# Order of the Sync queue's DMAs in a fused cross-attention kernel, and a gather cut into four batches

## The chip, the core and the metric

One core of one Trainium2 chip runs the whole program. The metric is the device time of one execution in microseconds (us). TensorE (PE, with its weight loads as PEld), VectorE (DVE), ScalarE (ACT), GpSimd (POOL) and SyncE (SP) each run their own list of instructions in order and meet at semaphores. All DMAs of this kernel are issued by SP, one after the other, on one hardware queue that 16 DMA engines serve.

## The reference

Two transformer layers over 8 batches of 100 query rows and a context of 361 rows, 512 columns wide. Layer L0 holds two cross-attentions of 16 heads with head size 128, each with one extra key and value that are learned, and a feed-forward block; layer L1 holds a cross-attention of 16 heads with head size 32 and a feed-forward block. The change touches the two attentions of L0 alone:

```python
qh = layer_norm(x) @ wq + bq                        # (b, 100, 16, 128)
kh = concat(ctx @ wk + bk, bias_k)                  # 361 keys and one extra key
vh = concat(ctx @ wv + bv, bias_v)
w  = softmax(qh . kh / sqrt(128))                   # (b, 16, 100, 362)
x  = x + (w . vh) @ wo + bo                         # twice, then feed-forward, then L1
```

## The kernel before

Every f32 matrix product runs as three TensorE passes over a high and a low part of each operand: ScalarE writes the high part, and VectorE or GpSimd subtracts it from the source for the low part.

**Folding.** L0 never forms keys and values. The queries are multiplied with `wk` first (`fold`), so the logits are taken straight against the transposed context `ctxT`; and the probabilities are multiplied with the natural context `ctxN` (`value_sums`), whose result is multiplied with `wv` (`values`) and then `wo` (`project`).

**Groups.** The 16 heads go in groups of 5, 5 and 6, over two halves of four batches and two attentions: 12 groups G (0 to 11; groups 2, 5, 8 and 11 have 6 heads). A group has two phases. In the *projection phase* the jobs q, v, k and o run over weight tiles of 128x512: v and o still belong to the group before, q and k to this one. A tile is loaded by SP into one of three `stage` buffers (`load_jobs`); the load of a tile waits until the tile three places earlier has been split (`w_ready`). In the *attention phase* the rows of heads x queries are cut into tiles, 4 a batch of 125 rows with 5 heads, 5 a batch of 120 rows with 6. With n tiles a batch, the loop over steps i takes at each step the logits of tile i, the transposes of tile i-2 and, n+2 steps behind the first tile of a batch, the value sums of one of the four chunks c of `ctxN` (128 columns each).

**The natural context.** `ctxN` has one buffer for each chunk. The load of chunk c for batch b (`load_ctxN`, L707) waits until the sum of batch b-1 over that chunk has ended; ScalarE splits it two steps later (`natural_high`), in its program order between the copies that empty the logits' and sums' banks; then GpSimd (batches 0 to 2) or VectorE (batch 3) makes the low part (`natural_low`), and the sums of batch b over the chunk may start.

**The extra key's probability.** VectorE copies column 0 of each probability tile to `p0_col` (L1842). When a batch's tiles are through, SP writes its columns to DRAM, one 4-byte element after the other (`save_p0`, L714), and a batch later reads them back as a row spread over all 128 partitions (`spread_p0`, L723, 250 or 300 KB). VectorE uses the rows in the next projection phase. In the profile these are `p_rows<-p_col` and `p_all<-p_rows`.

**The extra key's logits.** They come out of the projection phase as 12 rows, are written to DRAM (`save_e`, L731) and gathered back with one row of the tile on each partition (`load_e`, L742: two DMAs, 125x16 or 120x20 elements of 4 bytes, each element apart). VectorE adds the two halves for the whole group (`extra_add`, L1804), and copies a column into the bank ahead of each logits tile (`put_extra`, L1818).

**What sets the order.** Each engine's list is written out by hand. SP's stands at the end of the `sync` block: inside the projection loop `load_jobs`, `save_e` and `load_e`; inside the attention loop, step by step, `load_ctxT` for the batch after next, `save_p0`, `spread_p0`, then `load_ctxN`. SP waits in that order: what stands behind a wait on SP is not issued, and what is issued is served behind what was issued before it.

Of the kernel before, what the change touches and what calls it, by code (L numbers as in the profile page):

```python
# [6 lines left out]
ALU = mybir.AluOpType  # L7
# [7 lines left out]
NB = BATCH // 2  # L15
ROWS = NB * LQ
# [17 lines left out]
NG = 12  # L34
# [39 lines left out]
def heads(G):  # L74

    return GROUP_HEADS[G % 3] if 0 <= G < NG else 0
# [6 lines left out]
def tile_rows(G):  # L83
    return TILE_ROWS[heads(G)]


def tiles_of(G):

    return heads(G) * LQ // tile_rows(G)
# [81 lines left out]
def group_steps(G):  # L171
    return sum_step(G, NB - 1, DC - 1, passes(G) - 1) + 1
# [91 lines left out]
def build(nc, T, out):  # L264
# [13 lines left out]
    with ExitStack() as ctx:  # L278
# [28 lines left out]
        e_part = sb("e_part", [P, 2, 20], F32)  # L307
# [52 lines left out]
        def sem(name):  # L360
            return ctx.enter_context(nc.semaphore(name))
# [16 lines left out]
        S.e_mm = sem("e_mm")  # L378
        S.e_copied = sem("e_copied")
        S.e_out = sem("e_out")  # L380
        S.e_in = sem("e_in")
        S.e_ready = sem("e_ready")
        S.e_put = sem("e_put")
        S.oc_mm = sem("oc_mm")
# [281 lines left out]
        def _(sp):  # L666
# [59 lines left out]
            def save_e(G):  # L726

                n = heads(G)
                sp.wait_ge(S.e_copied, G + 1)
                for k in range(2):  # L730
                    sp.dma_start(e_dram[G, k, 0:n * ROWS].rearrange("(b h q) -> h b q", b=NB, h=n),  # L731
                                 e_rows[k * MAXH:k * MAXH + n, :].rearrange("h (b q) -> h b q", b=NB))\
                        .then_inc(S.e_out, 16)

            def load_e(G):

                size = tile_rows(G)
                sp.wait_ge(S.e_out, 32 * (G + 1))
                if G:
                    sp.wait_ge(S.e_ready, G)  # L740
                for k in range(2):
                    sp.dma_start(e_part[0:size, k, 0:NB * tiles_of(G)],  # L742
                                 e_dram[G, k, 0:heads(G) * ROWS].rearrange("(t r) -> r t", r=size),
                                 allow_slow_non_contiguous=True)\
                        .then_inc(S.e_in, 16)

            def save_q(Q):
                half, j = divmod(Q, 4)
# [80 lines left out]
            for G in range(NG + 1):  # L829
                if G == NG:  # L830
                    spread_p0(G - 1, NB - 1)
                for j in range(FIRST_JOB[G], FIRST_JOB[G + 1]):
                    load_jobs(j + 1 + MS + STAGE)
                    if 0 < G < NG and j - FIRST_JOB[G] == 2:
                        spread_p0(G - 1, NB - 1)
                    if G < NG and j - FIRST_JOB[G] == heads(G) + 1:
                        save_e(G)
                    if G < NG and j - FIRST_JOB[G] == heads(G) + 3:
                        load_e(G)
                    if G == 0 and j == 5:  # L840
                        sp.dma_start(xT[:, 1], T["x"][1]).then_inc(S.x_in[1], 16)
                if G == NG:
                    break
                n = tiles_of(G)
                for i in range(group_steps(G)):
                    if G in RAW_GROUPS and i in (0, 1):
                        save_ctxT(NB * G + i)
                    if G in RAW_GROUPS and i in (2 * n, 3 * n):
                        save_ctxT(NB * G + i // n)
                    if i < NB * n and i % n == n - 1:  # L850
                        if i // n < NB - 1:
                            load_ctxT(NB * G + i // n + 2)
                        save_p0(G, i // n)
                        if i // n > 0:
                            spread_p0(G, i // n - 1)
                    for b, c, k in sums_at(G, i):
                        if k == passes(G) - 1 and b < NB - 1:
                            load_ctxN(G, b + 1, c)
                        elif k == passes(G) - 1 and G < NG - 1:
                            load_ctxN(G + 1, 0, c)  # L860
                    if i == group_steps(G) - 4:
                        load_ctxT(NB * G + NB + 1)
            for F in range(NF):
                if F == NF - 1:
                    save_k(0)
# [859 lines left out]
        def _(dve):  # L1725
# [71 lines left out]
                dve.wait_ge(S.proj_hi, PROJ_HIGH[PROJ_AT[key]])  # L1797
                rest(qu_head(1, c, h), by_batch(proj_bank(key)), qu_head(0, c, h)).then_inc(S.proj_done, 1)

            def extra_add(G):  # L1800

                n, size = NB * tiles_of(G), tile_rows(G)
                dve.wait_ge(S.e_in, 32 * (G + 1))
                nc.vector.tensor_tensor(e_col[0:size, 0:n], e_part[0:size, 0, 0:n], e_part[0:size, 1, 0:n], ALU.add)\  # L1804
                    .then_inc(S.e_ready, 1)

            def put_extra(n):

                G = TILES[n][0]
                size, at = tile_rows(G), n - TILE[G, 0, 0]  # L1810
                dve.wait_ge(S.e_ready, G + 1)
                if n < 2:
                    dve.wait_ge(S.s_mm, n + 1)
                elif at < 2:
                    dve.wait_ge(S.proj_mm, proj_after(G))
                else:
                    dve.wait_ge(S.nm_ready, n - 1)
                nc.vector.tensor_copy(bank[2 + n % 2][0:size, 1:2], e_col[0:size, at:at + 1]).then_inc(S.e_put, 1)  # L1818
# [174 lines left out]
            for G in range(NG + 1):  # L1993
                k = 0
                late = None
                for kind, g, h in PROJ[G]:
                    if G == NG and (kind, h) == ("o", MAXH - 1):
                        gelu_low(0)
                    if kind == "q":
                        query_low(g, h)  # L2000
                    elif kind == "k":
                        for c in range(DC):
                            fold_low(g, h, c)
                    elif kind == "v":
                        value_add(g, h)
                    if late is not None:
                        value_low(*late)
                        late = None
                    if kind == "v":
                        if PROJ[G][PROJ[G].index((kind, g, h)) + 1][0] == "k":  # L2010
                            late = (g, h)
                        else:
                            value_low(g, h)
                    if (kind, h) == ("o", heads(G - 1) - 1):
                        if G < NG:
                            extra_add(G)
# [9 lines left out]
                    break  # L2026
                first, n = TILE[G, 0, 0], NB * tiles_of(G)
                if G == 0:
                    extra_add(G)
                    put_extra(first)  # L2030
                for i in range(group_steps(G)):
                    if i < n:
                        maximum(first + i)
                    if G == 0 and i == 0:
                        put_extra(first + 1)
                    if i + 2 < n:
                        put_extra(first + i + 2)
                    if LAG <= i < n + LAG:
                        turned_low(first + i - LAG)
# [152 lines left out]
```

## Time and profile before

| | us |
|---|---|
| median of three runs | 2299.52 (2296.36 to 2306.69) |
| the profiled execution | 2293.59 |
| its span, first to last instruction | 2291.8 |
| TensorE busy in it | 2137.0 (93%) |
| TensorE not busy | 154.8 (2291.8 - 2137.0) |
| mean granted TensorE clock | 0.971 of full |

Reading it: TensorE is the busy engine by far (VectorE 57%, ScalarE 49%, GpSimd 37%), so time is won or lost in the 154.8 us in which it stands still, and in how fast it is clocked. The 12 groups take the span's first 1626 us; the feed-forward blocks and L1 the rest. "DMA share" in the views below is the mean busy share of the 16 DMA engines.

### The profile page before, as it was taken

How to read it: one execution, taken by the hardware profiler on the slowest of the kernel's cores; microseconds unless marked ns; L12 is line 12 of the kernel's file. 1: busy time of each engine (PE TensorE's matmuls, PEld its weight loads, DVE VectorE, ACT ScalarE, POOL GpSimd, SP SyncE). 2: the span in 40 equal slices, each digit the busy share in tenths (PEclk: the TensorE clock that was granted, in tenths of full speed). 3: DMA queues.
4: the chain of work that ended last, by engine and by line, in shares of the span. 5: the costliest groups of instructions: out<-in, count | busy, mean ns of one | idle time of the engine just before them, and what ended most of it. 6: DMA issues, size and time to landing. Idle time of an engine off the chain costs nothing.

```text
span 2291.8 us, 34450 instructions
## 1 busy us (share of the span) xinstructions
PE 2137.0 (93%) x11876; PEld 2004.6 (87%) x11876; DVE 1312.3 (57%) x3230; ACT 1117.3 (49%) x2520; POOL 844.0 (37%) x770
## 2 busy tenths in 40 slices
PE   6999998999999999999999999999899989898999
PEld 5889898988989889898998989899899878786999
DVE  5647475564647646464664646476354487668341
ACT  5444445444444544443453444355365476557464
POOL 4133342523335243343523434252356411022355
PEclk9999999999999999999999999999999999999899
DMA  4745444374453545445454545534353565755243
GB/s 145 200 116 144 112 121 66 112 205 111 130 131 100 102 115 145 108 124 131 104 99 114 145 111 130 126 110 98 99 153 109 161 179 160 203 147 144 70 123 115
DMA packets 231410, 293.32 MB, mean 128 GB/s; under 512 B 112456, under 2 KB 157640, under 8 KB 231240
## 3 DMA queue, kind: packets, MB, share of 16 engines
q1 hardware_dynamic: 231240, 291.14, 49.0%
q8 instruction: 97, 1.59, 0.3%
q14 instruction: 73, 0.60, 0.1%
HBM read 258.84 MB, written 28.95 MB: 126 GB/s over the span
## 4 chain that ended last, share of the span: by engine, by line
PE 67%; DMA 11%; ACT 8%; DVE 6%; issue 3%; POOL 3%; SPq 2%; ACTq 0%; POOLq 0%; DVEq 0%
PE bank L1027 62%; DMA ctxN_raw<-in_ctx 7%; PE bank L1136 2%; DMA k<-k_parts 2%; DMA stage<-in_wk 2%; POOL mring L939 1%; ACT QU L1438 1%; DVE QU L1731 1%; PE bank L1101 1%; ACT mring L1438 1%; ACT prob L1554 1%; ACT pT L1438 1%; POOL ctxN L984 1%; PE bank L1307 1%; DVE prob L1918 1%
## 5 line engine op out<-in xcount | busy, mean ns | idle before, releaser
L939 POOL TENSOR_TENSOR mring<-stage,mring 128x512 fp32r<-128x512 f32 x389 | 513.7, 1326 | 345.9 <-ACT mring L1438 330.5
L1027 PE MATMUL bank<-pT,ctxN 128*128 128x500 f32 (+3 forms) x2304 | 492.7, 366 | 58.0 <-DVE ctxN L1731 28.2
L1731 DVE TENSOR_TENSOR QU<-bank,QU 128x400 fp32r<-128x400 f32 (+2 forms) x512 | 275.8, 570 | 369.6 <-ACT QU L1438 368.4
L1027 PEld LDWEIGHTS bank<-pT,ctxN 128*128 128x128 f32 (+1 forms) x2304 | 390.4, 199 | 108.7 <-DVE ctxN L1731 32.6
L1027 PE MATMUL bank<-ctxT,QU 128*125 128x362 f32 (+1 forms) x2496 | 455.7, 333 | 11.8 <-DVE ctxT L1731 6.3
L1027 PEld LDWEIGHTS bank<-ctxT,QU 128*125 128x125 f32 (+1 forms) x2496 | 418.4, 186 | 23.1 <-issue 8.4
L984 POOL TENSOR_TENSOR ctxN<-ctxN_raw,ctxN 128x384 fp32r<-128x384 f32 x144 | 147.1, 1031 | 552.7 <-ACT ctxN L1438 552.7
L1027 PE MATMUL bank<-hT,mring 128*128 128x400 f32 x1656 | 327.9, 350 | 11.1 <-ACT hT L1438 6.7
L1027 PEld LDWEIGHTS bank<-hT,mring 128*128 128x128 f32 x1656 | 306.4, 191 | 20.0 <-issue 7.3
L1438 ACT ACTIVATE QU<-bank 128x400 fp32r<-128x400 f32 (+2 forms) x512 | 238.6, 500 | 159.9 <-PE bank L1027 157.1
L1438 ACT ACTIVATE pT<-bank 128x375 fp32r<-128x375 f32 (+2 forms) x336 | 152.4, 454 | 237.1 <-PE bank L1136 213.1
L937 POOL TENSOR_SCALAR mring<-stage 128x512 fp32r<-128x512 f32 x141 | 99.4, 705 | 333.7 <-PE bank L1027 315.7
L1488 ACT ACTIVATE prob<-prob,stat 125x362 f32<-125x362 f32 (+1 forms) x208 | 123.6, 594 | 123.3 <-DVE prob L1826 123.3
L1731 DVE TENSOR_TENSOR pT<-bank,pT 128x375 fp32r<-128x375 f32 (+2 forms) x336 | 170.9, 509 | 16.0 <-ACT pT L1438 13.9
L1438 ACT ACTIVATE mring<-stage 128x512 fp32r<-128x512 f32 x248 | 151.6, 625 | 33.6 <-DMA stage<-in_wk 23.0
L1027 PE MATMUL bank<-QU,mring 128*128 128x400 f32 x768 | 153.4, 349 | 13.1 <-DVE QU L1731 12.1
L1438 ACT ACTIVATE ctxN<-ctxN_raw 128x384 fp32r<-128x384 f32 x192 | 98.5, 517 | 121.7 <-DMA ctxN_raw<-in_ctx 121.5
L1027 PEld LDWEIGHTS bank<-QU,mring 128*128 128x128 f32 x768 | 141.7, 191 | 17.8 <-issue 15.7
L1826 DVE TENSOR_SCALAR_CACHE_REDUCE prob<-bank 125x362 f32<-125x362 f32 (+1 forms) x208 | 110.6, 532 | 78.0 <-PE bank L1027 74.5
L1027 PE MATMUL bank<-v_parts,mring 128*128 128x400 f32 x768 | 149.8, 343 | 2.2 <-DVE v_parts L1727 2.2
L1027 PE MATMUL bank<-qT,mring 128*128 128x400 f32 x768 | 150.6, 345 | 0.6 <-DVE tmp L1862 0.2
L1027 PE MATMUL bank<-part,mring 128*128 128x400 f32 x756 | 147.3, 343 | 2.5 <-POOL mring L939 2.1
(110 smaller groups left out, 2703.6 us busy)
## 6 DMA issues: line engine op xcount, KB each, us to landing
ctxT<-c_parts SPq DMA_DIRECT2D x96, 724.0 KB, 5.7
ctxN_raw<-in_ctx SPq DMA_DIRECT2D x192, 192.0 KB, 2.9
k<-k_parts SPq DMA_DIRECT2D x96, 181.0 KB, 3.6
stage<-in_wq SPq DMA_DIRECT2D x64, 256.0 KB, 2.6
stage<-in_wk SPq DMA_DIRECT2D x64, 256.0 KB, 2.7
stage<-in_wv SPq DMA_DIRECT2D x64, 256.0 KB, 2.6
stage<-in_wo SPq DMA_DIRECT2D x64, 256.0 KB, 2.6
stage<-in_fa SPq DMA_DIRECT2D x64, 256.0 KB, 2.6
```

The lines of the kernel that those rows point to most:

```text
L937: nc.gpsimd.tensor_scalar(hi, src, 1.0, 1.0, ALU.mult, ALU.mult).then_inc(S.w_hi, 1)
L939: nc.gpsimd.tensor_tensor(lo, src, f32(hi), ALU.subtract).then_inc(S.w_ready, 1)
L984: nc.gpsimd.tensor_tensor(ctxN[:, c, 1, :], ctxN_raw[:, c, 1, :], f32(ctxN[:, c, 0, :]), ALU.subtract)\
L1027: mm = pe.matmul(dst, parts_l[a], parts_r[b], start=first and k == 0, stop=last and k == len(order) - 1)
L1101: mm = pe.matmul(bank[E_BANK][0:2 * MAXH, 0:ROWS].rearrange("p (b n) -> p b n", b=NB), extra_strip(G, h), q_head(p_, h), start=h == 0 and ...
L1136: mm = pe.transpose(bank[T_BANK[n % 2]][:, t * size:(t + 1) * size], prob[0:size, n % PB, t * P:(t + 1) * P], ident[0:size, 0:size])
L1307: mm = pe.transpose(bank[T1_BANK[u % 2]][:, t * LQ:(t + 1) * LQ], prob1[0:LQ, u % PB, t * P:(t + 1) * P], ident[0:LQ, 0:LQ])
L1438: return nc.scalar.activation(dst, src, ACT.Identity, bias=bias)
L1488: nc.scalar.activation(x, x, ACT.Exp, scale=-1.0, bias=nmax[0:size, k:k + 1], accum_out=denom[0:size, k:k + 1]).then_inc(S.exp_ready, 1)
L1554: nc.scalar.activation(x, x, ACT.Exp, scale=-1.0, bias=nmax[0:LQ, k:k + 1], accum_out=denom[0:LQ, k:k + 1]).then_inc(S.exp1_ready, 1)
L1731: return nc.vector.tensor_tensor(dst, src, f32(hi), ALU.subtract)
L1826: nc.vector.tensor_scalar(prob[0:size, k, 0:LT], bank[2 + n % 2][0:size, 1:LT + 1], -SCALE0, None, ALU.mult, ALU.min, accum_out=nmax[0:siz ...
```

## The change

Three things move, all of them on SP's list or hang from it; TensorE's, ScalarE's and GpSimd's lists stay as they are.

1. In the attention loop `load_ctxN` now stands ahead of the rest of its step, `load_ctxT` behind it (the last one of a group behind all of the group's steps), and `save_p0` with `spread_p0` come one to two steps later: at steps i with i % n == 1, so right behind a batch's chunk 3.
2. `load_e` gathers one batch at a time: four pairs of DMAs of 125x4 (or 120x5) elements, each behind a different weight tile. Each batch has its semaphore, and VectorE's `extra_add` runs four times a group, three of them inside the attention loop, at i + 2 a multiple of n.
3. In group 0 `save_e` stands one job earlier and the first `load_e` two jobs earlier.

```diff
-            def load_e(G):
-                size = tile_rows(G)
+            def load_e(G, b):
+                size, n = tile_rows(G), tiles_of(G)
                 sp.wait_ge(S.e_out, 32 * (G + 1))
                 if G:
-                    sp.wait_ge(S.e_ready, G)
+                    sp.wait_ge(S.e_ready, NB * (G - 1) + b + 1)
                 for k in range(2):
-                    sp.dma_start(e_part[0:size, k, 0:NB * tiles_of(G)],
-                                 e_dram[G, k, 0:heads(G) * ROWS].rearrange("(t r) -> r t", r=size),
+                    sp.dma_start(e_part[0:size, k, b * n:(b + 1) * n],
+                                 e_dram[G, k, b * size * n:(b + 1) * size * n].rearrange("(t r) -> r t", r=size),
...
-                    if G < NG and j - FIRST_JOB[G] == heads(G) + 1:
-                        save_e(G)
-                    if G < NG and j - FIRST_JOB[G] == heads(G) + 3:
-                        load_e(G)
+                    if G < NG:
+                        at = j - FIRST_JOB[G] - heads(G) - (1 if G else 0)
+                        if at == 0:
+                            save_e(G)
+                        if at - (2 if G else 1) in range(NB):
+                            load_e(G, at - (2 if G else 1))
...
-                    if i < NB * n and i % n == n - 1:
-                        if i // n < NB - 1:
-                            load_ctxT(NB * G + i // n + 2)
-                        save_p0(G, i // n)
-                        if i // n > 0:
-                            spread_p0(G, i // n - 1)
                     for b, c, k in sums_at(G, i):
                         if k == passes(G) - 1 and b < NB - 1:
                             load_ctxN(G, b + 1, c)
                         elif k == passes(G) - 1 and G < NG - 1:
                             load_ctxN(G + 1, 0, c)
-                    if i == group_steps(G) - 4:
-                        load_ctxT(NB * G + NB + 1)
+                    if i < NB * n - 1 and i % n == n - 1:
+                        load_ctxT(NB * G + i // n + 2)
+                    if n <= i < (NB + 1) * n and i % n == 1:
+                        save_p0(G, i // n - 1)
+                        if i // n > 1:
+                            spread_p0(G, i // n - 2)
+                load_ctxT(NB * G + NB + 1)
...
-            def extra_add(G):
+            def extra_add(G, b):
...
                     if i + 2 < n:
+                        if (i + 2) % tiles_of(G) == 0:
+                            extra_add(G, (i + 2) // tiles_of(G))
                         put_extra(first + i + 2)
```

Place one is SP's list in the second half of group 1's attention phase (5 heads), from the chunks of batch 2 on. Before:

```order
L707 DMA ctxN_raw<-in_ctx 128x384 x4
L700 DMA ctxT<-c_parts 128x1448 x2
L714 DMA p_rows<-p_col 125x4x1
L723 DMA p_all<-p_rows 128x500
L707 DMA ctxN_raw<-in_ctx 128x384 x4
L714 DMA p_rows<-p_col 125x4x1
L723 DMA p_all<-p_rows 128x500
L707 DMA ctxN_raw<-in_ctx 128x384 x4
L700 DMA ctxT<-c_parts 128x1448 x2
L707 DMA ctxN_raw<-in_ctx 128x384 x3
```

The same place in the changed kernel:

```order
L707 DMA ctxN_raw<-in_ctx 128x384 x2
L700 DMA ctxT<-c_parts 128x1448 x2
L707 DMA ctxN_raw<-in_ctx 128x384 x2
L714 DMA p_rows<-p_col 125x4x1
L723 DMA p_all<-p_rows 128x500
L707 DMA ctxN_raw<-in_ctx 128x384 x4
L714 DMA p_rows<-p_col 125x4x1
L723 DMA p_all<-p_rows 128x500
L707 DMA ctxN_raw<-in_ctx 128x384 x4
L700 DMA ctxT<-c_parts 128x1448 x2
```

Before, a run of four chunk loads reads chunk 1, 2, 3 of a batch and chunk 0 of the next, so the pair of L714 and L723 stands ahead of a chunk 1. Now the run is chunks 0 to 3 of one batch, the pair stands ahead of the next batch's chunk 0, and the last pair ahead of the next group's.

Place two is SP's list in the projection phase of group 1, around the gather `e_part<-e_rows` among the weight tiles (`stage<-in_w`). Before:

```order
L673 DMA stage<-in_wo 128x512
L673 DMA stage<-in_wv 128x512
L742 DMA e_part<-e_rows 125x16x1 x2
L673 DMA stage<-in_wk 128x512
L673 DMA stage<-in_wo 128x512
L673 DMA stage<-in_wk 128x512
```

The same place in the changed kernel:

```order
L673 DMA stage<-in_wv 128x512
L742 DMA e_part<-e_rows 125x4x1 x2
L673 DMA stage<-in_wk 128x512
L742 DMA e_part<-e_rows 125x4x1 x2
L673 DMA stage<-in_wo 128x512
L742 DMA e_part<-e_rows 125x4x1 x2
L673 DMA stage<-in_wk 128x512
L742 DMA e_part<-e_rows 125x4x1 x2
L673 DMA stage<-in_wo 128x512
```

The first pair has the place of the old one; three more follow behind the next three weight tiles, so four tiles instead of one stand behind a gather.

Place three is SP's list in group 0's projection phase (`e_rows<-e_rows` is `save_e`). Before:

```order
L673 DMA stage<-in_wq 128x512 x3
L841 DMA xT<-in_x 128x1600
L673 DMA stage<-in_wq 128x512
L731 DMA e_rows<-e_rows 5x4x100 x2
L673 DMA stage<-in_wq 128x512
L673 DMA stage<-in_wv 128x512
L742 DMA e_part<-e_rows 125x16x1 x2
L673 DMA stage<-in_wv 128x512
```

The same place in the changed kernel:

```order
L673 DMA stage<-in_wq 128x512 x3
L731 DMA e_rows<-e_rows 5x4x100 x2
L842 DMA xT<-in_x 128x1600
L673 DMA stage<-in_wq 128x512
L742 DMA e_part<-e_rows 125x4x1 x2
L673 DMA stage<-in_wq 128x512
```

The first quarter of the gather now stands two weight tiles earlier than the whole did.

## Rows read from the trace of the kernel before

**Rows 1.** TensorE's waits, whole span: who, whom; us, times, longest.

```profile
PE bank L1027 <- DVE QU L1731: 34.0, 20, 3.8
PE bank L1027 <- DVE ctxN L1731: 28.2, 8, 4.5
...
PE bank L1027 <- DVE pT L1731: 9.1, 4, 2.3
```

**Rows 2.** SP's timeline, end of group 1: start us, us, what, times.

```profile
231.61 4.70 SPq L707 DMA_DIRECT2D ctxN_raw<-in_ctx  x2
...
240.60 0.54 SPq L723 DMA_DIRECT2D p_all<-p_rows  x1
241.19 6.47 SPq L707 DMA_DIRECT2D ctxN_raw<-in_ctx  x4
```

**Rows 3.** Timeline of ScalarE, VectorE, TensorE there; in brackets: idle before.

```profile
240.34 0.59 ACT L1438 ACTIVATE QU<-bank 128x500 fp32r<-128x500 f32 x1 [0.56 <-PE bank L1027]
...
241.19 0.53 ACT L1438 ACTIVATE ctxN<-ctxN_raw 128x384 fp32r<-128x384 f32 x1
...
247.91 0.52 ACT L1438 ACTIVATE ctxN<-ctxN_raw 128x384 fp32r<-128x384 f32 x1 [4.23 <-DMA ctxN_raw<-in_ctx]
...
243.93 0.55 DVE L1731 TENSOR_TENSOR ctxN<-ctxN_raw,ctxN 128x384 fp32r<-128x384 f32 x1
...
242.76 4.54 PE L1027 MATMUL bank<-pT,ctxN 128*128 128x500 f32 x18
250.14 7.96 PE L1027 MATMUL bank<-pT,ctxN 128*128 128x500 f32 x27 [2.84 <-DVE ctxN L1731]
```

**Rows 4.** DMA from issue to landing: the 192 of L707, the 48 of L723.

```profile
DMA to landing us min/median/max: 2.3/2.9/10.2
...
DMA to landing us min/median/max: 3.2/7.2/10.8
```

**Rows 5.** TensorE's timeline, end of group 2.

```profile
396.08 8.10 PE L1027 MATMUL bank<-pT,ctxN 128*128 128x300 f32 x40 [3.07 <-DVE QU L1731]
```

**Rows 6.** TensorE's waits in sums of group 2 and of group 11.

```profile
PE bank L1027 <- DVE QU L1731: 4.4, 3, 3.1
...
PE bank L1027 <- DVE QU L1731: 6.3, 3, 3.4
```

**Rows 7.** Group 0: VectorE's timeline, then TensorE's two waits from 50 to 60.

```profile
56.87 0.17 DVE L1804 TENSOR_TENSOR e_col<-e_part 125x16 f32<-125x16 f32 x1 [6.58 <-DMA e_part<-e_rows]
...
PE bank L1027 <- DVE bank L1818: 4.1, 1, 4.1
PE bank L1027 <- DVE QU L1731: 1.3, 1, 1.3
```

**Rows 8.** Timeline around the gather of group 3: SP, ScalarE, TensorE.

```profile
434.21 3.81 SPq L742 DMA_DIRECT2D e_part<-e_rows  x2
438.06 2.64 SPq L673 DMA_DIRECT2D stage<-in_wk  x1
...
442.99 0.63 ACT L1438 ACTIVATE mring<-stage 128x512 fp32r<-128x512 f32 x1 [3.58 <-DMA stage<-in_wk]
...
444.77 3.69 PE L1027 MATMUL bank<-QU,mring 128*128 128x400 f32 x12 [2.31 <-DVE QU L1731]
```

**Rows 9.** Two windows: stretch, us, TensorE busy (instructions), clock, DMA share, GB/s.

```profile
250.97:254.38 3.41, 3.41 (x10) 0.50 0.70 285
243.20:246.61 3.41, 3.41 (x16) 1.00 0.76 57
```

**Rows 10.** Half-clock windows summed: eight after 5-head sums, five in 6-head sums, all sixteen.

```profile
sum 30.70, PE 28.73; mean PE 3.59
...
sum 37.55, PE 28.08; mean PE 5.62
...
sum 78.48, PE 67.04; mean PE 4.19
```

**Rows 11.** SP's timeline, the weight tile behind the gather of group 2 (6 heads).

```profile
288.67 1.43 SPq L673 DMA_DIRECT2D stage<-in_wk  x1
```

More of the change, by code:

```diff
@@ L380, in build @@
         S.e_out = sem("e_out")
-        S.e_in = sem("e_in")
+        S.e_in = [sem(f"e_in{b}") for b in range(NB)]
         S.e_ready = sem("e_ready")
@@ L733, in save_e @@
                         .then_inc(S.e_out, 16)
-            def load_e(G):
-                size = tile_rows(G)
+            def load_e(G, b):
+                size, n = tile_rows(G), tiles_of(G)
                 sp.wait_ge(S.e_out, 32 * (G + 1))
                 if G:
-                    sp.wait_ge(S.e_ready, G)
+                    sp.wait_ge(S.e_ready, NB * (G - 1) + b + 1)
                 for k in range(2):
-                    sp.dma_start(e_part[0:size, k, 0:NB * tiles_of(G)],
-                                 e_dram[G, k, 0:heads(G) * ROWS].rearrange("(t r) -> r t", r=size),
-                                 allow_slow_non_contiguous=True)\
-                        .then_inc(S.e_in, 16)
+                    sp.dma_start(e_part[0:size, k, b * n:(b + 1) * n],
+                                 e_dram[G, k, b * size * n:(b + 1) * size * n].rearrange("(t r) -> r t", r=size),
+                                 allow_slow_non_contiguous=True).then_inc(S.e_in[b], 16)
             def save_q(Q):
@@ L1798, in fold_low @@
                 rest(qu_head(1, c, h), by_batch(proj_bank(key)), qu_head(0, c, h)).then_inc(S.proj_done, 1)
-            def extra_add(G):
-                n, size = NB * tiles_of(G), tile_rows(G)
-                dve.wait_ge(S.e_in, 32 * (G + 1))
-                nc.vector.tensor_tensor(e_col[0:size, 0:n], e_part[0:size, 0, 0:n], e_part[0:size, 1, 0:n], ALU.add)\
+            def extra_add(G, b):
+                n, size = tiles_of(G), tile_rows(G)
+                a = slice(b * n, (b + 1) * n)
+                dve.wait_ge(S.e_in[b], 32 * (G + 1))
+                nc.vector.tensor_tensor(e_col[0:size, a], e_part[0:size, 0, a], e_part[0:size, 1, a], ALU.add)\
                     .then_inc(S.e_ready, 1)
@@ L1810, in put_extra @@
                 size, at = tile_rows(G), n - TILE[G, 0, 0]
-                dve.wait_ge(S.e_ready, G + 1)
+                dve.wait_ge(S.e_ready, NB * G + TILES[n][1] + 1)
                 if n < 2:
@@ L2015, in _ @@
                         if G < NG:
-                            extra_add(G)
+                            extra_add(G, 0)
                             put_extra(TILE[G, 0, 0])
@@ L2028, in _ @@
                 if G == 0:
-                    extra_add(G)
+                    extra_add(G, 0)
                     put_extra(first)
```

## Prediction

> **What bounds it now.** TensorE is busy for 2137.0 of 2291.8 us, so I read first what it waits for. In the attention groups three lines carry it [rows 1]: 28.2 us in 8 waits for the low part of `ctxN`, 34.0 us in 20 waits for `QU`, and 9.1 us in 4 waits for `pT`. The 8 waits are one in each 5-head group; the one to look at is group 1's. There SP issues the spread at 240.60, behind `save_p0`, and only then the loads of batch 3's chunks 1 to 3 and the next group's chunk 0 [rows 2]. ScalarE stands 4.23 us until chunk 1 has landed and splits it at 247.91; TensorE had finished at 247.30 (242.76 + 4.54) and starts the sum over that chunk at 250.14, after 2.84 us [rows 3]. Chunk 1's buffer was free at 240.3, when TensorE released the bank that ScalarE empties at 240.34 [rows 3]; a chunk load takes 2.3 us with nothing ahead of it, and a spread 7.2 by its median [rows 4]. So 4 to 5 us of queue stand between the buffer and its data.
>
> In the 6-head groups the same queue shows as waits for `QU`: ScalarE stands before a chunk's load, cannot empty the sums' bank behind it, and TensorE stands, 3.07 us at the end of group 2 [rows 5]. There are three such waits in each of four groups, 4.4 us in group 2 and 6.3 in group 11 [rows 6], 20.7 us in all. Of the 34.0, 1.3 lies in group 0 [rows 7], and 34.0 - 20.7 - 1.3 = 12.0 us is left: 7 waits in the projection phases, each behind a gather into a 5-head group. In group 3 the two gathers and the weight load behind them keep SP from 434.21 to 440.70, ScalarE gets its tile at 442.99 after 3.58 us, and TensorE loses 2.31 [rows 8].
>
> These waits also cost clock. Soon after the wait that ends at 250.14 the granted clock is 0.50 for 3.41 us (1.2 instead of 2.4 GHz), and TensorE shows 10 matmuls where an equal stretch at full clock shows 16 [rows 9]: 0.38 of the time lost by the count, 0.50 by the two levels. I take 0.44. TensorE worked 28.73 us at half clock after the 5-head waits, 28.08 in the 6-head sums, and 67.04 in all; the other 10.23 are three stretches of 3.41, two behind gathers and one in group 0 [rows 10].
>
> **The change, term by term.**
>
> *A. 5-head sums.* Chunk 1 of batch 3 can be issued at 240.3 and lands about 242.6; ScalarE's split of it is next in line near 243.7, and VectorE's subtract follows its copy of the sum before. For chunk 0, which was not late, that subtract ended at 244.48 (243.93 + 0.55), half a us before its sum began (242.76 + 4.54 / 2 = 245.03) [rows 3]. Chunks 1 to 3 have the same chain at the same pace, so the wait goes, with a margin of about 0.5 us. I leave 0.3 us a group. 28.2 - 2.4 + 0.44 x 28.73 = 38.4 us.
>
> *B. 6-head sums.* Chunk 2 of batch 3 no longer stands behind the spread, nor chunk 2 of batches 1 and 2. The 9.1 us for `pT` [rows 1] stay: VectorE makes them by its own work. I take 18.0 of 20.7. A `pT` wait of 2.3 us is as long as the gather's wait in rows 8, and two of the seven such waits brought the half clock; so I leave a stretch of 3.41 us in two of the four groups: 0.44 x (28.08 - 6.82) = 9.4. Together 27.4 us.
>
> *C. The gather.* The same elements go in four pairs. Whole, they cost the queue 6.5 us in a 5-head group (434.21 to 440.70) [rows 8]; a quarter is 1.6. The upper bound is that every pair costs TensorE what the whole does, 2.31 us [rows 8]; the lower is nothing, if the pair fits between two weight tiles. The nearest row is a 6-head gather, which held the tile behind it for 1.43 us [rows 11], with no wait on TensorE there. That is close to 1.6, so most of a pair is hidden by the three stage buffers; but four tiles in a row are late now, and each buffer's delay passes to the third tile after it. I take 0.7 of 12.0 + 0.44 x 6.82 = 15.0: 10.5 us. Ends for the sum: +15.0 and, with 0.4 us lost at each of 11 x 4 pairs, -17.6.
>
> *D. Group 0.* VectorE waits 6.58 us for the gather and TensorE 4.1 [rows 7]. A quarter, issued two tiles earlier, lands before VectorE asks; left is the order put, maximum, put behind the second logits tile, about 0.5. 4.1 - 0.5 + 0.44 x 3.41 = 5.1 us.
>
> *E. What is added.* There are 36 small additions on VectorE, 0.17 us for the 16 columns of now [rows 7]. The first of a group's three new ones falls in steps without sums, where VectorE has least room: 12 x 0.17 = 2.0 us lost; the other 24 lie in steps where it waits for TensorE anyway. Ends 0 and 36 x 0.17 = 6.1. The 72 more DMA issues stand on SP while it waits for GpSimd's splits: nothing. The last `load_ctxT` of a group stands behind all its steps; its data are wanted one batch into the next group, and the weight tile behind it is asked for three tiles ahead: nothing.
>
> *What the pair delays instead.* It is now issued behind batch 2's chunk 3 (231.61 on the old clock), one step ahead of batch 3's chunk 0 (issued by 236.0, so landed by 238.3) [rows 2, 4]. With the median of 7.2 us [rows 4] from 232.4 the spread lands at 239.6 and chunk 0 at 239.9. ScalarE took it at 241.19 [rows 3]: 1.3 us of cover. If that is gone, TensorE waits there.
>
> **Sum.** 38.4 + 27.4 + 10.5 + 5.1 - 2.0 = 79.4 us. Against the profiled execution: 2293.6 - 79.4 = 2214.2. The median of the runs is 5.9 us above that execution: 2299.5 - 79.4 = 2220.1; I say 2220. The ceiling is 28.2 + 20.7 + 12.0 + 4.1 + 0.44 x 67.04 = 94.5 us, or 2205.
>
> **Rivals.**
>
> 1. *The wait moves to chunk 0.* If the spread takes its maximum of 10.8 us [rows 4], chunk 0 of batch 3 lands at 243.5, 2.3 us late, of which 0.5 is margin: 1.8 x 8 = 14.4 us back, and half of A's clock (6.3): 2299.5 - 58.7 = 2241. Against it: the median. Chance 0.12.
>
> 2. *The gather in quarters gives nothing* and costs 0.4 us a pair: 2299.5 - 68.9 + 17.6 = 2248. Chance 0.10.
>
> 3. *Slower: every quarter costs as much as the whole.* If the price of a gather lies in its being one and not in its elements, TensorE loses 2.31 us at 44 places, 101.6 us, against 68.9 of the other terms: 2299.5 + 32.7 = 2332. It decides from 68.9 / 44 = 1.57 us a pair. Against it: the tile behind a gather is held 2.64 us in group 3 and 1.43 in group 2 [rows 8, 11], with more elements in group 2, so a gather has no fixed price. Chance 0.03. The Trainium skill speaks for it: "DMA: Bandwidth & Descriptors", section "Rules for kernel authors", wants many small transfers coalesced, since under 64 KB one pays mostly overhead; by that, some 8 KB cut into four is paid four times. The two rows just named do not agree.
>
> 4. *The clock does not come back*, since other waits keep it low: 79.4 less 12.6 + 9.4 + 2.1 + 1.5 of clock is 53.8: 2246. For it: the `pT` waits stay. Chance 0.08.
>
> 5. *The change does not do what it says:* the chunks come earlier and TensorE then waits as long for the splits. A and B fall to a third: (38.4 + 27.4) / 3 + 15.6 - 2.0 = 35.5: 2264. Against it: chunk 0's rows in A. Chance 0.05.
>
> No change at all: 0.02. My forecast: 0.60.
>
> **Range and chances.** From below the ceiling, by the runs' own spread, to past rival 2: 2200 to 2256 leaves out rivals 3 and 5 and a part of the rest. Faster by over 0.5% (about what a measurement of this kernel can tell from no change) 0.93, within 0.5% 0.03, slower 0.04.
>
> **What would show it.** TensorE's waits for `ctxN` a few us instead of 28.2; ScalarE's waits for `ctxN_raw` far smaller; the waits for `QU` in groups 2, 5, 8, 11 a few us, with `pT` still near 9.1; half-clock time in the groups under 20 us instead of 78. C is wrong if the waits for `QU` in the projection phases stay near 12 us or new ones stand behind `stage`; D if TensorE still waits over 1 us at the third logits tile. The whole is wrong if chunk 0 of batch 3 lands later than ScalarE asks for it.

## The result and the profile after

The changed kernel takes 2195.49 us (median of eight runs, 2188.52 to 2201.36) beside 2298.67 us (2294.37 to 2306.69) of the kernel before: a ratio of 0.9548, 95% interval 0.9528 to 0.9567. That is 103.2 us less, where 79.4 had been forecast, and 4.5 us under the lower end of the range. The profiled executions differ by 97.0 us (2293.59 and 2196.56), their spans by 97.2.

**Where it came from.** The twelve groups end where TensorE turns to the last `v` jobs, at 1626.32 us before and 1527.63 now. The windows of the kernel before are start, groups and rest; the columns are stretch, us, busy time (instructions) of TensorE, its weight loads, VectorE, ScalarE and GpSimd, then granted clock, DMA share, GB/s:

```profile
0.00:48.69 48.69, 34.92 (x145) 28.79 (x146) 29.89 (x53) 26.50 (x51) 22.23 (x27) 0.89 0.50 163
48.69:1626.32 1577.63, 1487.56 (x8369) 1402.05 (x8367) 914.61 (x2282) 708.44 (x1624) 578.52 (x537) 0.97 0.49 122
1626.32:2291.80 665.48, 614.56 (x3365) 573.75 (x3364) 367.81 (x897) 382.35 (x846) 243.28 (x207) 0.97 0.49 139
```

The same three of the changed kernel:

```profile
0.00:48.69 48.69, 33.54 (x146) 27.54 (x146) 31.71 (x53) 26.94 (x51) 22.51 (x27) 0.93 0.49 159
48.69:1527.63 1478.94, 1452.98 (x8367) 1378.60 (x8366) 920.10 (x2317) 708.48 (x1624) 577.28 (x536) 1.00 0.51 130
1527.63:2194.60 666.97, 615.44 (x3365) 574.42 (x3364) 367.46 (x897) 382.31 (x846) 243.30 (x207) 0.97 0.50 139
```

The groups are 98.7 us shorter, and the rest, which the change does not touch, is 1.5 longer. TensorE's idle time in the groups went from 90.1 (1577.63 - 1487.56) to 26.0 us, 64.1 less. Its busy time fell by 34.6 us with the same matmuls to do. That second part is the clock for the most part, 0.97 before and 1.00 (rounded) after; 4.5 us of it stay open (under *Not in the list* below).

TensorE's waits after, in answer to [rows 1] and [rows 7]:

```profile
PE bank L1027 <- DVE pT L1731: 9.1, 4, 2.3
...
PE bank L1027 <- DVE ctxN L1731: 1.4, 1, 1.4
PE bank L1027 <- DVE QU L1731: 1.3, 1, 1.3
...
PE bank L1027 <- DVE bank L1819: 0.5, 1, 0.5
```

Of 28.2 us for `ctxN` one wait of 1.4 is left, for chunk 3 in group 3. Of 34.0 for `QU` the 1.3 of group 0 are left. So all 20.7 of the 6-head sums and all 12.0 of the projection phases are gone. The 9.1 for `pT` stayed, as forecast.

At the end of group 1, SP's timeline of the changed kernel, in answer to [rows 2]:

```profile
222.81 9.42 SPq L707 DMA_DIRECT2D ctxN_raw<-in_ctx  x4
232.28 0.34 SPq L714 DMA_DIRECT2D p_rows<-p_col  x1
232.72 0.58 SPq L723 DMA_DIRECT2D p_all<-p_rows  x1
234.16 6.53 SPq L707 DMA_DIRECT2D ctxN_raw<-in_ctx  x4
```

The four chunks of batch 3 are issued in one run from 222.81, and the pair follows them. ScalarE, VectorE and TensorE there, in answer to [rows 3]:

```profile
228.02 0.53 ACT L1438 ACTIVATE ctxN<-ctxN_raw 128x384 fp32r<-128x384 f32 x1
230.39 0.53 ACT L1438 ACTIVATE ctxN<-ctxN_raw 128x384 fp32r<-128x384 f32 x1
...
233.13 0.55 DVE L1731 TENSOR_TENSOR ctxN<-ctxN_raw,ctxN 128x384 fp32r<-128x384 f32 x1
...
229.59 10.75 PE L1027 MATMUL bank<-pT,ctxN 128*128 128x500 f32 x45
```

No bracket follows ScalarE's splits of chunk 0 (228.02) and chunk 1 (230.39): it does not stand idle for either. VectorE's subtract for chunk 1 ends at 233.68 (233.13 + 0.55). TensorE runs 45 matmuls without a break, nine for a chunk, and chunk 1 of batch 3 is the third nine, from about 229.59 + 2 x 2.15 = 233.89. The wait is gone with a margin of 0.2 us, where the prediction had estimated half a us. ScalarE's waits for `ctxN_raw` over the whole span were 121.5 us before (us, times, longest):

```profile
ACT ctxN L1438 <- DMA ctxN_raw<-in_ctx: 121.5, 39, 7.2
```

and now, in the view of that tile (us, times):

```profile
  DMA ctxN_raw<-in_ctx: 5.6, 5
```

The gather of group 3, in answer to [rows 8], SP and then TensorE:

```profile
410.44 1.00 SPq L742 DMA_DIRECT2D e_part<-e_rows  x2
411.49 1.27 SPq L673 DMA_DIRECT2D stage<-in_wk  x1
...
413.89 1.39 SPq L673 DMA_DIRECT2D stage<-in_wo  x1
...
416.39 1.39 SPq L673 DMA_DIRECT2D stage<-in_wv  x1
417.88 0.89 SPq L742 DMA_DIRECT2D e_part<-e_rows  x2
418.81 1.45 SPq L673 DMA_DIRECT2D stage<-in_wk  x1
...
418.56 2.37 PE L1027 MATMUL bank<-QU,mring 128*128 128x400 f32 x12
420.76 2.35 PE L1027 MATMUL bank<-qT,mring 128*128 128x400 f32 x12
422.94 2.32 PE L1027 MATMUL bank<-v_parts,mring 128*128 128x400 f32 x12
```

Each of the four tiles behind a pair is held 1.27 to 1.45 us on SP, as the 1.43 of [rows 11] suggested, and TensorE has no wait there.

Half-clock time in the groups is three stretches, each behind a wait for `pT`. Their sum, in answer to [rows 10]:

```profile
sum 10.23, PE 10.22 PEld 10.22 DVE 2.66 ACT 1.26 POOL 0.00; mean PE 3.41 PEld 3.41 DVE 0.89 ACT 0.42 POOL 0.00
```

### The profile page after: what moved, and what is told of

Read it like the earlier page. It is cut to its first block, busy times and chain, and to the rows that moved or that the text cites. A ratio compares the mean times of both kernels' runs of the same rounds, so it can differ in the third digit from the quotient of the medians.

```text
span 2194.6 us, 34591 instructions
## 1 busy us (share of the span) xinstructions
PE 2102.0 (96%) x11876; PEld 1980.6 (90%) x11876; DVE 1319.3 (60%) x3266; ACT 1117.7 (51%) x2520; POOL 843.1 (38%) x770
## 4 chain that ended last, share of the span: by engine, by line
PE 79%; DVE 6%; ACT 6%; POOL 3%; DMA 3%; issue 3%; SPq 1%; ACTq 0%; POOLq 0%; DVEq 0%
PE bank L1027 74%; PE bank L1136 3%; DMA k<-k_parts 2%; POOL mring L939 1%; PE bank L1101 1%; ACT prob L1554 1%; POOL ctxN L984 1%; ACT mring L1438 1%; DVE prob L1919 1%; PE bank L1307 1%; DVE hT L1727 1%; SPq L789 1%; DVE ctxT L1731 1%; DVE QU L1731 1%; PE bank L1296 1%
## 5 line engine op out<-in xcount | busy, mean ns | idle before, releaser
L1027 PE MATMUL bank<-pT,ctxN 128*128 128x500 f32 (+3 forms) x2304 | 468.1, 354 | 10.5 <-DVE pT L1731 9.1
L1027 PEld LDWEIGHTS bank<-pT,ctxN 128*128 128x128 f32 (+1 forms) x2304 | 373.2, 191 | 53.9 <-DVE pT L1731 13.0
L1027 PEld LDWEIGHTS bank<-v_parts,mring 128*128 128x128 f32 x768 | 139.6, 188 | 3.1 <-POOL mring L939 2.8
```

The source lines that it names most:

```text
L1027: mm = pe.matmul(dst, parts_l[a], parts_r[b], start=first and k == 0, stop=last and k == len(order) - 1)
```

## The experiments

Sixteen runs in four comparisons, each beside the kernel before on the chip of that comparison (one chip inside a comparison, another in the next). Medians in us:

| kernel | comparison | time | before there | ratio, 95% interval |
|---|---|---|---|---|
| attention part alone | 1 | 2218.2 | 2314.7 | 0.958 (0.954 to 0.962) |
| gather part alone | 1 | 2296.9 | 2314.7 | 0.992 (0.990 to 0.994) |
| pair alone | 1 | 2220.7 | 2314.7 | 0.959 (0.955 to 0.963) |
| `ctxT` alone | 1 | 2338.4 | 2314.7 | 1.011 (1.005 to 1.016) |
| changed kernel | 2 | 2197.1 | 2286.2 | 0.962 (0.959 to 0.964) |
| norm moved | 2 | 2188.1 | 2286.2 | 0.959 (0.956 to 0.962) |
| waits put back | 2 | 2232.6 | 2286.2 | 0.977 (0.975 to 0.980) |
| attention part alone | 3 | 2214.6 | 2287.0 | 0.968 (0.965 to 0.971) |
| changed kernel | 3 | 2196.9 | 2287.0 | 0.961 (0.957 to 0.965) |
| pairs back to back | 3 | 2219.1 | 2287.0 | 0.971 (0.967 to 0.975) |
| norm and mean moved | 3 | 2179.8 | 2287.0 | 0.954 (0.951 to 0.957) |
| gather part alone | 4 | 2282.3 | 2296.5 | 0.993 (0.991 to 0.995) |
| changed kernel | 4 | 2199.9 | 2296.5 | 0.956 (0.953 to 0.960) |
| `ctxT` kept, rest changed | 4 | 2198.7 | 2296.5 | 0.956 (0.953 to 0.959) |

The kernel before was also run once for its trace in comparisons 2 and 4.

### Which part of the change, and which transfer

The theory: the pair of the probability columns stands ahead of the chunk loads and makes the waits in the sums; the gather is a separate cost. The rival: `ctxT`, the larger transfer ahead of the chunks, makes them.

The attention part alone is the new attention loop in the kernel before.

> The attention loop's part alone: chunk loads first, pairs and ctxT behind; the gather whole and at its old place. If the queue's order alone makes the waits in the sums, TensorE's waits for ctxN (26.8 us of 28.2) and for QU in the 6-head sums (20.7) go as in the changed kernel, with half of the 46.6 us of half-clock work (28.73 + 28.08 - 10.2): 70.8 us, so 2298.7 - 70.8 = 2228. By the prediction's terms A and B it is 65.8: 2233. If the split gather has a share in it, for instance through the place of the small additions, less than 50 us come: above 2249. The waits for QU in the projection phases (12.0 us) and for the third logits tile (4.1) stay in each case.

The gather part alone is the rest of the diff with the old attention loop.

> The gather's part alone: four pairs at four places, and group 0's earlier start; the attention loop in its old order. If quarters are hidden whole, 12.0 + 3.6 us of waits and half of 10.2 us of half-clock work go: 20.7, so 2278. By the prediction's terms C, D and E it is 15.6 - 2.0: 2285. If quarters gave nothing and cost 0.4 us each (rival 2), 5.1 - 17.6 - 2.0: 2313. TensorE's waits for ctxN (28.2) stay in each case.

The pair alone:

```diff
                     if i < NB * n and i % n == n - 1:
                         if i // n < NB - 1:
                             load_ctxT(NB * G + i // n + 2)
-                        save_p0(G, i // n)
-                        if i // n > 0:
-                            spread_p0(G, i // n - 1)
...
+                    if n <= i < (NB + 1) * n and i % n == 1:
+                        save_p0(G, i // n - 1)
+                        if i // n > 1:
+                            spread_p0(G, i // n - 2)
```

> Only the pair of the probability columns is moved behind chunk 3; ctxT stays ahead of the chunk loads and the gather whole. If the pair is what delays the chunks, the waits for ctxN go from 28.2 to about 1.4 (batch 3 has no ctxT ahead of its chunks) and 14.4 us of clock with them; of the 20.7 us in the 6-head sums, where ctxT also stands ahead of a chunk in batches 1 and 2, a half or more goes: 2298.7 - 41.2 - 10 to 29 = 2228 to 2248. If ctxT is what delays them, the waits for ctxN stay near 28 and the time near 2290.

`ctxT` alone:

```diff
-                        if i // n < NB - 1:
-                            load_ctxT(NB * G + i // n + 2)
...
-                    if i == group_steps(G) - 4:
-                        load_ctxT(NB * G + NB + 1)
+                    if i < NB * n - 1 and i % n == n - 1:
+                        load_ctxT(NB * G + i // n + 2)
+                load_ctxT(NB * G + NB + 1)
```

> Only the loads of ctxT are moved behind the chunk loads of their step; the pair stays where it was and the gather whole. If the pair delays the chunks, the waits for ctxN stay near 28 us and at most a part of the 20.7 us in the 6-head sums goes: 2284 to 2299. If ctxT delays them, most of 70 us goes: about 2230.

The pair alone gains 94.0 us and the whole attention part 96.5; that is one result within their runs. Both are more than had been expected (70.8 for the whole part). The kernel before takes 16.0 us more here than in the first measurement (2314.7 and 2298.7), with a mean granted clock of 0.962 to 0.971 in its runs; in comparison 3, where it had 2287.0 and 0.972 to 0.977, the attention part gained 72.4. In the pair's trace TensorE has no wait for `ctxN` left in the list, and 14.2 us for `QU`, near the 13.3 of the projection phases and group 0 in the kernel before (12.0 + 1.3). So the pair was the cause, and in the 6-head sums too, where only a part had been expected of it. No run moves the store without the spread. The DMA records of the kernel before point to the spread: at the end of group 1 the 4-byte packets of the store have started by 241.7 and the 128 packets of the spread end at 244.5; at the end of group 2 this is 386.8 and 393.7. `ctxT` alone makes the kernel 23.7 us slower, which had not been expected (2284 to 2299 us). TensorE's waits in its trace:

```profile
PE bank L1026 <- DVE ctxN L1730: 40.8, 8, 6.3
PE bank L1026 <- DVE QU L1730: 36.8, 22, 3.6
...
PE bank L1026 <- DMA ctxT<-c_parts: 15.0, 6, 3.4
```

The waits in the sums stay, and 15.0 us come for `ctxT` itself, which the kernel before does not have. Moved behind a chunk load that still stands behind the pair, it lands 10.5 us after its issue by the median, against 5.7 in the kernel before, and TensorE waits for it six times.

Whether `ctxT` has a share once the pair is out of the way was asked in comparison 4: the changed kernel with the loads of `ctxT` at their old places, beside the changed kernel.

> The changed kernel, as the base of the next: 2195 to 2198 as in three comparisons so far.

> The changed kernel with the loads of ctxT back at their old places, ahead of the chunk loads of their step. Moved alone, they made the kernel slower; the pair alone gained as much as the whole attention part (2220.7 against 2218.2). If the move of ctxT is worth nothing once the pair is gone, the time is within 3 us of the changed kernel. If it is needed in the 6-head groups, where ctxT stands ahead of a chunk in batches 1 and 2, some 2 to 5 us of waits for QU are back: up to 2204.

2198.7 and 2199.9: no difference. Its one wait for `ctxN` is a little longer, 4.2 us instead of 2.8 in two, and no wait for `QU` came back. Of the three edits in the attention loop, moving the pair did the work; moving `ctxT` alone did harm, and within the change it does nothing measurable.

The gather part was also taken alone. It gained 17.8 us in comparison 1, but its trace had 36.7 us of waits for `ctxN`, more than any trace before. So it was repeated beside the kernel before.

> The kernel before, for its trace beside the next one's on one chip. Its waits for ctxN were 28.2 and 27.6 us in two traces; they are the measure for the 36.7 us that the gather's part alone showed on another chip.

> The gather's part alone again. If its 36.7 us of waits for ctxN were the chip's, they lie within 2 us of those of the kernel before on this chip, and the part gains what it gains behind the other order, 17.8 us. If the split gather lengthens the waits in the sums (8 to 9 us more of them), the part alone gains less than it does behind the new order.

The waits of the gather part alone in comparison 4:

```profile
PE bank L1028 <- DVE ctxN L1732: 31.5, 8, 4.6
PE bank L1028 <- DVE QU L1732: 22.6, 11, 3.4
```

and of the kernel before there:

```profile
PE bank L1027 <- DVE QU L1731: 36.1, 20, 3.2
PE bank L1027 <- DVE ctxN L1731: 29.2, 8, 5.1
```

The waits for `ctxN` differ by 2.3 us, a little more than the 2 us set as the bound, so a small lengthening by the split gather is not excluded; the larger part of the excess in the 36.7 was probably that comparison's own, though no trace of the kernel before was taken there. The waits for `QU` fall by 13.5. The part alone gains 14.2 us, against 17.8 in comparison 1 and 17.8 behind the new order (next section), so the two parts add up to within some 4 us.

### Why the gather is hidden

The prediction had kept 30% of the gather's cost, because four late tiles in a row might pass their delay on. Two theories: the quarters are hidden because each stands behind a tile of its own; or a quarter is simply small. A kernel with all four pairs at one place tells them apart.

```diff
-                        if at - (2 if G else 1) in range(NB):
-                            load_e(G, at - (2 if G else 1))
+                        if at == (2 if G else 1):
+                            for b in range(NB):
+                                load_e(G, b)
```

> The attention loop's part alone again, beside the changed kernel on one chip, so that the difference is the gather's part on top of it. Its first trace has 14.2 us of waits for QU and 4.7 for the logits bank where the changed kernel's first trace has 1.3 and 0.5: 17.1 us of waits, and with half of the 10.2 us of half-clock work that the gather's waits had before, 22: 17 to 22 above the changed kernel. By the prediction's terms C, D and E (10.5 + 5.1 - 2.0) it would be 13.6.

> The changed kernel once more, as the base of the other three: near 2196 (2195.5 and 2197.1 so far, beside kernels before of 2298.7 and 2286.2).

> The changed kernel with its four pairs of gathers one behind the other at one place, that of the first; the same elements in the same eight transfers, group 0's start as early as now. If it is the spreading over four weight tiles that hides them, the projection phases wait again as with the whole gather: 12.0 us and some 3.4 of clock, 15 above the changed kernel. If the smaller size alone is what helps, 0 to 3 above it. If eight transfers in a row cost more than two, over 20.

The gather part on top of the attention part is worth 2214.64 - 2196.87 = 17.8 us, at the lower end of what the traces gave and above the prediction's 13.6. Back to back, 22.2 us are lost between medians and 16.6 between the traces (spans 2210.7 and 2194.1), where 15 had been expected, and over 20 if eight transfers cost more than two; the medians would be the second case, the traces the first. Its four runs spread over 15 us (2212.5 to 2227.2), the slower ones at a lower granted clock (0.982 against 0.988), and the trace is that of the fastest. So it is the spreading that hides the quarters; that eight transfers cost no more than two is shown for the traced run alone. SP, ScalarE and TensorE at the gather of group 3 in that kernel:

```profile
410.98 5.60 SPq L742 DMA_DIRECT2D e_part<-e_rows  x8
416.62 0.77 SPq L673 DMA_DIRECT2D stage<-in_wk  x1
...
419.68 0.63 ACT L1439 ACTIVATE mring<-stage 128x512 fp32r<-128x512 f32 x1 [3.47 <-DMA stage<-in_wk]
...
421.46 2.44 PE L1028 MATMUL bank<-QU,mring 128*128 128x400 f32 x12 [2.20 <-DVE QU L1732]
```

It is the picture of [rows 8] again: ScalarE waits 3.47 us for the tile (3.58 with the whole gather) and TensorE 2.20 (2.31). Eight transfers and the tile behind them hold SP for 6.41 us (410.98 to 417.39), where the two large ones and the tile held it for 6.49 (434.21 to 440.70) [rows 8]. So cutting this gather did not change its price on the queue. That the price follows the number of elements, as the prediction had it (a quarter for a quarter), holds for one shape only. The gather of group 2 has more elements (120x20 instead of 125x16, twice), and with the tile behind it [rows 11] it held SP for 3.82 us (286.28 to 290.10):

```profile
286.28 2.34 SPq L742 DMA_DIRECT2D e_part<-e_rows  x2
```

What makes the 120 rows cheaper is not shown here.

The Trainium skill, "DMA: Bandwidth & Descriptors", section "Rules for kernel authors", wants small transfers coalesced, the rule behind rival 3; the rows of 6.41 and 6.49 us do not bear that out here. The same section says that a non-contiguous last dimension becomes one descriptor per element, and the trace agrees: from 434.2 to 441.5 us the DMA records of the kernel before have 4026 packets of 4 bytes, and the gather has 4000 elements.

### What a wait costs in clock

The forecast charged the half clock with 0.44 of the work done in it. To price it with nothing else changed, 16 small copies were put on VectorE ahead of the subtract for chunk 1 of batch 3 in the eight 5-head groups of the changed kernel.

```diff
+                for _ in range(16 if c == 1 and heads(G) == 5 else 0):
+                    if delayed[0]:
+                        dve.wait_ge(S.again, delayed[0])
+                    nc.vector.tensor_copy(extra_raw[:, 0, :], extra_raw[:, 1, :]).then_inc(S.again, 1)
+                    delayed[0] += 1
                 rest(ctxN[:, c, 1, :], ctxN_raw[:, c, 1, :], ctxN[:, c, 0, :]).then_inc(S.cN_last, 1)
```

> The kernel before once more, for a trace beside the others on their chip. Four kernels ran beside a kernel before with a median of 2314.7 us, 16 above the 2298.7 of the first comparison, and the gather's part alone left 36.7 us of waits for ctxN where the first trace has 28.2. If that is the chip, this trace shows some 37 us too; if the split gather makes it, 28.

> The changed kernel once more, beside the next two. If its time no longer hangs on when chunks land, it is near 2195 whatever the kernel before takes on this chip; if a slower chip slows it likewise, the ratio is 0.955 again.

> The changed kernel with 16 small copies on VectorE, about 3 us in all, ahead of the subtract of chunk 1 of batch 3 in the eight 5-head groups, so that TensorE waits there about 2.5 to 3 us again with nothing else on the queue changed: 20 to 24 us of waits. If each wait brings half a clock over 3.6 us of work as before, 8 x 3.6 / 2 = 14.4 us come on top: 2195.5 + 34 to 38 = 2230 to 2234; by the factor 0.44 of the prediction 12.6: 2228 to 2232. If the half clock had come from the queue's transfers and not from the waits, no clock is lost: 2216 to 2220.

The changed kernel is at 2197.1, unmoved, while the kernel before is at 2286.2 this time. The trace of the kernel before has 27.6 us of waits for `ctxN`. With the waits put back the time is 35.5 us longer (2232.60 - 2197.12), as expected with half a clock behind each wait; without the clock 20 to 24 had been expected. The waits in that kernel (us, times, longest), against 2.2 in one in the changed kernel beside it:

```profile
PE bank L1028 <- DVE ctxN L1734: 22.5, 8, 2.8
```

VectorE's copies in group 1, and the sum of the eight half-clock stretches, one behind each wait (the first is 6.83 us long, the others 3.41):

```profile
239.44 3.29 DVE L1972 COPY extra_raw<-extra_raw 128x16 f32<-128x16 f32 x16
```

```profile
sum 30.70, PE 29.60 PEld 23.72 DVE 7.82 ACT 2.43 POOL 0.00; mean PE 3.70 PEld 2.96 DVE 0.98 ACT 0.30 POOL 0.00
```

Each of the eight waits brought its half clock, although nothing was put on the queue: the DMA share in these stretches is 0.26 to 0.51, where it was 0.57 to 0.86 in the eight of the kernel before. The account closes: 20.3 us of waits (22.5 - 2.2), half of 29.60 us is 14.8, and half of 10.2 is 5.1, because three more of the waits for `pT` were followed by a stretch in this trace than in the one beside it; 40.2 in all, and the spans differ by 40.1 (2232.9 and 2192.8). TensorE's busy time alone, for the same 11876 matmuls, differs by 19.7 (2123.4 and 2103.7), beside 14.8 + 5.1 = 19.9. So the factor is 0.50, as the two levels give it, and a wait of 2.8 us in the sums (22.5 / 8) costs 4.7, with 14.8 / 8 of clock. The Trainium skill, "TensorE: Matmul & The Clock Gate", section "Terms", counts half of the time at half rate as lost; the trace agrees with it.

### A faster version

The waits for `pT` are made by VectorE's own work, the last step of a layer norm in groups 2, 5, 8 and 11. It was moved behind the last transposes. The second of its two hunks:

```diff
-                    if G in LN_GROUP and i in (19, 20):
-                        norm_low(LN_GROUP[G], (2 * (i - 19), 2 * (i - 19) + 1))
+                    if G in LN_GROUP and i in (22, 23):
+                        norm_low(LN_GROUP[G], (2 * (i - 22), 2 * (i - 22) + 1))
```

The first moves ScalarE's part, `norm_high`, from steps 18 and 19 to 21 and 22. In a second kernel both parts stand one step later still, and TensorE's matmul for the mean moved two steps later (from 3 to 5).

> The changed kernel with the layer norm's last step (norm_high, norm_low) moved behind the last tile's transposes, from steps 18 to 20 to steps 21 to 23 of groups 2, 5, 8, 11. TensorE's four waits for pT (9.1 us) should go. If the half clock follows from such a wait, the three stretches behind them go too, 10.2 us of work at half clock, so 9.1 + 5.1 = 14.2 us: 2181. If the clock is low for another reason, 9.1: 2186. If the norm comes too late for the next group's queries, waits for hT take the place: 2195 or above.

> The changed kernel with two steps of the layer norm moved in groups 2, 5, 8, 11: norm_high and norm_low to steps 22 to 24, behind the last transposes, and TensorE's norm_mean from step 3 to 5. The first alone gave 2188.1 against 2197.1. The second should take TensorE's four waits for lnb (5.2 us) too: 9.0 + 5.2 = 14 below the changed kernel, near 2182. If VectorE's norm_centre then waits for the mean and holds up the tiles behind it, 9 or less.

The first gave 9.0 us (2197.12 to 2188.12), but the two sets of runs overlap at one run. The 14.2 that included the clock was not reached: in the trace of the changed kernel beside it only one of the four `pT` waits was followed by a half-clock stretch, against three in the first trace. The waits for `pT` fell from 9.1 to 1.5 us, and with half of that one stretch (1.7) this makes 9.3. The second gave 17.1 us (2196.87 to 2179.79), with runs of 2177.70 to 2182.30 against 2191.78 to 2202.32. Its four waits for `lnb` (5.5 us in the changed kernel beside it) are gone from the list and those for `pT` are small:

```profile
PE bank L1027 <- DVE pT L1731: 1.5, 4, 0.4
```

So the best kernel is the changed one with these norm steps moved: 0.9535 of the kernel before (0.9505 to 0.9565) on a chip where the changed one stands at 0.9611.

## Why the prediction was right on the order of the queue and too low in its sum

| term | forecast, us | by the two traces: waits + half of the half-clock work, us |
|---|---|---|
| A, 5-head sums | 38.4 | 26.8 + 14.4 = 41.2 |
| B, 6-head sums | 27.4 | 20.7 + 8.9 = 29.6 |
| C, the gather | 10.5 | 12.0 + 3.4 = 15.4 |
| D, group 0 | 5.1 | 3.6 + 1.7 = 5.3 |
| E, additions | -2.0 | 0 |
| not in the list | 0 | 7.2 |
| the groups | 79.4 | 98.7 |

The forecast of 2220.1 is 24.6 us above the 2195.5 measured: 19.3 in the groups (98.7 - 79.4) and 7.0 in the base, less 1.7 that the rest lost.

*A held.* The queue's order was the cause, the splits followed at once, and one wait of 1.4 us was left against 2.4 allowed. Only the clock factor was small: 28.73 / 2 is 14.4, not 12.6.

*B was mis-sized.* "I take 18.0 of 20.7" left 2.7 us of waits, and none stayed. That `pT` stays and keeps some half clock was right: three stretches of 3.41 us, where two were allowed, so (28.08 - 10.22) / 2 = 8.9.

*C failed, and is the largest miss among the five terms.* "[F]our tiles in a row are late now, and each buffer's delay passes to the third tile after it. I take 0.7" charged TensorE for a delay that the buffers swallow whole: the tiles behind the four pairs are each held 1.27 to 1.45 us, and no projection wait is left. The whole of 12.0 us and of the clock behind it (6.82 / 2) came back. The nearest row, 1.43 us with no wait on TensorE [rows 11], had pointed to it. The 17.8 us between the attention part and the changed kernel lie between the 20.7 of C and D by the first pair of traces (15.4 + 5.3) and the 15.6 of the prediction's terms. The waits are sure, as none is left in any trace of the changed kernel; the 3.4 of clock are not, as in the three traces with the pair moved and the gather whole only one of its waits in the projection phases was followed by half clock.

*D held:* TensorE's wait at the third logits tile is 0.5 us, as forecast.

*E was charged too much.* The additions were to cost 2.0 us, and the list of TensorE's waits has no new one behind them.

*Not in the list.* A seventeenth half-clock stretch of 3.41 us, at 1131.61, behind group 8's wait for the mean, was left out of the sixteen; it is gone after (1.7 us). Other waits shrank by 1.0 us (64.1 - 63.1). The last 4.5 us are busy time of TensorE that half of 60.2 us of half-clock work does not account for (34.6 - 30.1). The ends of matmuls are modelled in the trace; what these 4.5 us are stays open.

*The rivals.* Chunk 0 was not late (rival 1). The quarters cost nothing (rivals 2 and 3). The clock came back with the waits (rival 4), and ScalarE's wait for the chunks fell from 121.5 to 5.6 us with TensorE's (rival 5).

*The range.* Its lower end came from a ceiling of 94.5 us, and the ceiling was too low: with 0.50 for the clock and all seventeen stretches (67.04 + 3.41 us) it is 28.2 + 20.7 + 12.0 + 4.1 + 35.2 = 100.2 us, 2199. The remaining step is the base. "The median of the runs is 5.9 us above that execution" was carried over to the changed kernel, whose profiled execution is 1.1 us above its median (2196.56 and 2195.49); so 97.0 us between executions became 103.2 between medians. The five comparisons show which side moves: the kernel before had medians of 2298.7, 2314.7, 2286.2, 2287.0 and 2296.5, the changed kernel 2195.5, 2197.1, 2196.9 and 2199.9 (it was not run in the one with 2314.7). The gain beside it was 103.2, 89.1, 90.1 and 96.6 us, each above the 79.4 forecast. The mean granted clock in the runs of the kernel before moves with its time: 0.966 on average in the comparison with 2314.7, 0.970 with 2296.5, 0.974 with 2287.0. That its time moves because it waits for transfers is likely, but its three traces (28.2, 27.6 and 29.2 us for `ctxN`, of executions at 2293.6, 2294.1 and 2298.2) are too close together to show it.

## What to carry to other kernels

On a queue that is served in order, put the load that the bottleneck's chain waits for ahead of bulk that is wanted a phase later; here that bulk was the pair of a store and a wide broadcast. Move one transfer at a time, since the one that looks large (`ctxT` here) may have to stay. Where half clock follows a wait of the busy engine, price it with half of the work done in it: 2.8 us became 4.7. A transfer made of many single elements is better spread over several buffered loads than cut and left in one place: the second cost 17 to 22 us here.

## What the runs showed of the hardware

A wait of 2.79 to 2.83 us of TensorE in the 5-head sums was followed by half clock eight times out of eight. The waits of 2.28 us for `pT` were followed by it once, three times and four times out of four in the three traces looked at, and the four of 1.57 us for `ctxT` in the same kernels never. One of 2.49 us for `QU`, with the pair alone, was not followed by it either. Cutting a gather of single elements in four did not change its cost on the queue (6.41 and 6.49 us with the tile behind it), while a gather of 4800 elements over 120 rows took 3.82 us and one of 4000 over 125 rows 6.49.
